# Local layers of a two-stage attention kernel: POOL clears before it makes tables, the gelu table is loaded ahead of its waits, TensorE runs matmuls of zeros in last-layer waits

## The chip, the cores and the metric

The kernel runs on the eight cores of one Trainium2 chip. Every core runs the same program on its own 256 of the 2048 tokens; nothing is exchanged between cores. The metric is the device time of one execution in microseconds (us), that of the slowest core. Each core has TensorE (PE, with its weight loads shown apart as PEld), VectorE (DVE), ScalarE (ACT), GpSimd (POOL) and SyncE (SP), which run their own instruction streams and meet at semaphores. In the last stage DMAs are issued by SP alone.

## What is computed

```python
h = _layernorm(x, axis=-1) * (1 + ca) + sa
x = x + ga * _L0_attn_ref(h, ...)          # causal attention, 16 heads of 64, 2048 tokens, rotary positions
h = _layernorm(x, axis=-1) * (1 + cb) + sb
x = x + gb * _L0_ffn_ref(h, ...)           # six local layers, below

for i in range(DEPTH):                     # DEPTH = 6
    x = attn_layer(shift_tokens(x), Wqkv[i], q_scale[i], k_scale[i], Wo[i]) + x
    x = ffn_layer(shift_tokens(x), ln_g[i], ln_b[i], W1[i], b1[i], W2[i], b2[i]) + x
# attn_layer: q, k l2-normalised and scaled, rotary with a decay, attention over the own
#             and the previous window of 32 tokens, output projection
def ffn_layer(x, g, bln, W1, b1, W2, b2):
    mu = x.mean(-1, keepdims=True)
    var = ((x - mu) ** 2).mean(-1, keepdims=True)
    xn = (x - mu) / jnp.sqrt(var + 1e-05) * g + bln
    a, gate = jnp.split(xn @ W1 + b1, 2, -1)
    return a * jax.nn.gelu(gate, approximate=False) @ W2 + b2
```

## The kernel before

There are three blocks. The first, `causal_attention`, is the causal attention over all 2048 tokens; it ends at about 525 us on the slowest core. The second, `windowed_layers`, holds the six local layers. The third, `write_out`, turns the result (L1510), copies it (L1516) and stores it (L1521). The change touches the second only.

A core computes its 256 tokens and the tokens ahead of them on which they depend, 480 places at the entry, fewer in each layer. A layer `l` has two spans of places, `s` = 0 (early, 66 to 240 places) and `s` = 1 (late, 192 places, two blocks of 96 queries), and two groups of eight heads, `g`. So a phase is `(l, s, g)`, and an item `j` is one block of queries in a phase. All data is kept transposed, with the 128 features in the partitions.

The order of all work is one list, `STEPS2`, made by `layers_steps()`: every engine goes through the same list and issues its own part of each step, in order. For an item the steps are `scores` (PE: the mask as a bf16 matmul, L1273, then 32-row products, L1281), `max` (DVE), `values` (PE L1255), `exp` (ACT), `divide` (DVE sums and inverts, POOL multiplies, L1136), two `turn` steps (PE transposes four heads each, L1293, ACT copies them to `probsT`, L1198) and `weigh` (PE L1306, ACT copies to `aoT`, L1190). Between them the list places the projections of later phases (`project` PE L1238 and DVE `parts` L1398, `squares` L1246, `rescale`) and, after a layer's second group, the pieces of the feed-forward part, one per place in the list: `output` (PE L1318, DVE adds to `xb`, L1438), `mean` (PE L1328, DVE `center` L1446, ACT `csquare` L1205), `variance` (PE L1334, ACT `rstd` L1209 and L1211), `normalise` (DVE L1454, L1464), three `gate` (PE L1344, DVE evictions to `gelu` and `hidden`, L1472), `gelu` (ACT L1216), `product` (DVE L1478) and `down` (PE L1353, DVE `xa`, L1485). The late span's projections of the next layer need the late span's `down`. At the very end, layer 5, the pieces of the late span have no other work beside them.

At the entry of the block DVE clears its constants and `xa[0]` and then gives `setup`, for which PE and ACT wait; ACT then loads the table for exp and ln (L1146). PE runs a `mean` over `x1T` (with `l` = None). DVE waits for `cleared` ahead of its whole list, thus ahead of the first `center`. POOL gives `cleared` after eight `make_tables` (L1102), read by `parts`, and four memsets (L1109); two casts follow (L1111, L1113), read by the first scores.

In ScalarE's step `gelu` the load of the gelu table is put by the compiler directly ahead of the activation, behind the waits for the three evictions of `gate`; the load back to exp and ln is written out behind it (L1217).

## Time and profile before

| | us |
|---|---|
| median of the 3 runs shown | 1246.99 |
| lowest and highest of them | 1186.94, 1272.62 |
| the profiled execution | 1188.36 |
| its span, slowest core (core 6) | 1186.6 |
| spans of the eight cores | 1171.5 to 1186.6 |
| busy: PE, DVE, ACT, POOL | 1002.7, 775.5, 524.5, 471.6 |

All timelines are of one profiled execution, on core 6 if nothing else is said; their times are from the first instruction of the program on that core. A row of a timeline gives start and length in us, engine, line, operation, what is written and read, the shape, the number of instructions merged into the row and, in brackets, how long the engine had been idle before it and what ended that. "PEclk" is the granted clock of TensorE as a share of 2.4 GHz; the rows show 1.00 or 0.50 and means of the two.

### The profile page before, as it was taken

What the parts mean: (1) busy time and instruction counts of PE and PEld (TensorE: products, weight loads), DVE (VectorE), ACT (ScalarE), POOL (GpSimd) and SP (SyncE); (2) the same over time, 40 slices, a digit from 0 to 9 for tenths busy, and PEclk for the clock granted to TensorE, in tenths of its full rate; (3) what the DMA queues carried; (4) which work ended last, traced back from release to release, by engine and by line L of the source; (5) the groups of instructions that cost most, each with busy time, mean ns of one, the idle gap of its engine ahead of it and who ended that gap; (6) DMA issues with size and microseconds to landing.
All of it is one profiled execution on the core that took longest, in us unless ns stands there. A gap on an engine that the chain in (4) does not pass through costs nothing. (4 is left out here: it accounts for less than half of the span.)

```text
span 1186.6 us, 17537 instructions; the slowest of 8 cores (1171.5 to 1186.6 us)
## 1 busy us (share of the span) xinstructions
PE 1002.7 (85%) x6120; PEld 670.9 (57%) x6120; DVE 775.5 (65%) x1131; ACT 524.5 (44%) x984; POOL 471.6 (40%) x406
## 2 busy tenths in 40 slices
PE   6649889988997899956898988989989989897885
PEld 3335446544554455524666766677667677675664
DVE  2756775668576757534763878487877777843642
ACT  3414344434443444423542665365565465633431
POOL 1204763376336735552432445243443443421210
PEclk9969999989998999986885999698998899966765
DMA  7164116312631254224000003002103103000000
GB/s 197 27 153 96 27 48 130 72 27 49 126 67 27 65 109 103 36 63 88 1 2 1 1 10 81 1 1 35 56 2 61 30 1 78 13 2 0 1 1 4
DMA packets 79302, 56.16 MB, mean 47 GB/s; under 512 B 56976, under 2 KB 66286, under 8 KB 76782
## 3 DMA queue, kind: packets, MB, share of 16 engines
q1 hardware_dynamic: 79216, 55.05, 21.0%
q8 instruction: 50, 0.82, 0.3%
q14 instruction: 36, 0.29, 0.1%
HBM read 23.44 MB, written 0.13 MB: 20 GB/s over the span
## 5 line engine op out<-in xcount | busy, mean ns | idle before, releaser
L425 ACT ACTIVATE pt<-ps 128x460 f32<-128x460 f32 (+3 forms) x256 | 129.6, 520 | 214.9 <-PE ps L558 139.1
L351 POOL TENSOR_TENSOR keysum<-pt,keysum 128x460 f32<-128x460 f32 (+3 forms) x148 | 167.6, 1132 | 115.9 <-ACT pt L425 106.4
L672 DVE TENSOR_REDUCE mpart<-ps 128x1 f32<-128x1024 f32 (+3 forms) x128 | 139.9, 1115 | 84.6 <-PE ps L532 76.2
L1136 POOL TENSOR_TENSOR probs<-probs,rden_l 96x1024 f32<-96x1024 f32 (+4 forms) x50 | 88.6, 1772 | 242.4 <-DVE rden_l L1429 242.3
L1127 POOL TENSOR_TENSOR rot<-parts 128x384 f32<-128x384 f32 (+6 forms) x96 | 103.2, 1080 | 157.3 <-DVE parts L1398 156.9
L557 PE MATMUL ps<-qx,kx 128*128 128x460 f32 (+3 forms) x256 | 115.6, 451 | 18.4 <-ACT qm L443 10.6
L1281 PE MATMUL ps<-qk 32*96 32x128 f32 (+4 forms) x1600 | 123.8, 302 | 0.0
L576 PE MATMUL ps<-pt,vv 128*64 128x460 f32 (+3 forms) x512 | 113.1, 554 | 0.0
L532 PE MATMUL ps<-kx,qx 128*128 128x512 f32 (+3 forms) x256 | 89.4, 435 | 26.5 <-DVE parts L653 9.9
L1281 PEld LDWEIGHTS ps<-qk 32*96 32x96 f32 (+4 forms) x1600 | 99.8, 174 | 20.5 <-issue 12.2
L1238 PE MATMUL ps<-xa,shared_a 128*128 128x224 f32 (+12 forms) x384 | 89.9, 369 | 22.4 <-DVE xa L1380 6.8
L1179 ACT ACTIVATE vb<-ps 128x512 f32<-128x512 f32 (+4 forms) x50 | 29.9, 597 | 156.0 <-PE ps L1255 155.8
L557 PEld LDWEIGHTS ps<-qx,kx 128*128 128x128 f32 x256 | 49.9, 195 | 79.1 <-issue 55.5
L558 PE MATMUL ps<-qm,km 66*128 66x460 f32 (+3 forms) x256 | 93.5, 365 | 0.0
L1238 PEld LDWEIGHTS ps<-xa,shared_a 128*128 128x128 f32 x384 | 69.3, 211 | 41.3 <-issue 12.9
L1246 PE MATMUL ps<-square,headones 128*128 128x224 f32 (+12 forms) x384 | 88.3, 357 | 3.2 <-ACT square L1153 2.2
L1415 DVE TENSOR_REDUCE negmax<-ps 96x8 f32<-96x1024 f32 (+4 forms) x50 | 55.6, 1113 | 43.8 <-PE ps L1281 43.8
L691 DVE TENSOR_TENSOR keysum<-pt,keysum 128x460 f32<-128x460 f32 (+2 forms) x76 | 71.7, 943 | 7.3 <-ACT pt L425 6.4
L1246 PEld LDWEIGHTS ps<-square,headones 128*128 128x128 f32 x384 | 68.0, 205 | 14.1 <-ACT square L1153 10.6
L1406 DVE SCALAR_TENSOR_TENSOR qk<-rnorm,rot 128x384 f32<-128x384 f32 (+6 forms) x96 | 73.6, 793 | 2.1 <-ACT rnorm L1166 1.8
L532 PEld LDWEIGHTS ps<-kx,qx 128*128 128x128 f32 x256 | 47.1, 202 | 48.5 <-issue 32.5
L1255 PE MATMUL ps<-wv_l,xa 128*128 128x512 f32 (+4 forms) x100 | 69.9, 787 | 0.0
(151 smaller groups left out, 1756.8 us busy)
## 6 DMA issues: line engine op xcount, KB each, us to landing
kx<-shared_a SPq DMA_DIRECT2D x24, 256.0 KB, 3.1
kx<-shared_b SPq DMA_DIRECT2D x24, 256.0 KB, 3.4
km<-shared_a SPq DMA_DIRECT2D x24, 256.0 KB, 4.0
shared_a<-in_Wqkv SPq DMA_DIRECT2D x24, 256.0 KB, 6.4
qx<-shared_c SPq DMA_DIRECT2D x64, 64.0 KB, 2.9
wv_l<-in_Wqkv SPq DMA_DIRECT2D x6, 512.0 KB, 6.3
wo_l<-in_Wo SPq DMA_DIRECT2D x6, 512.0 KB, 6.3
qm<-shared_c SPq DMA_DIRECT2D x32, 64.0 KB, 3.1
```

The lines of the kernel that those rows point to most:

```text
L351: nc.gpsimd.tensor_tensor(out, new, old, ALU.mult if first else ALU.add).then_inc(summed[False], 1)
L425: nc.scalar.activation(pt[:, (KB * n + kb) % PT_BUFFERS, q], score_bank(x)[:, q], ACT.Exp, scale=DH ** -0.5).then_inc(pt_ready, 1)
L532: mm = nc.tensor.matmul(slot(n)[:, c0 - k0:c1 - k0], qx[u][:, i * P:(i + 1) * P], kx[u][:, c0:c1], start=True, stop=c1 < keys)
L557: nc.tensor.matmul(bank[:, q0:CH], kx[u][:, keys], qx[u][:, q0:CH], start=True, stop=False)
L558: mm = nc.tensor.matmul(bank[:, q0:CH], km[u][:, keys], qm[u][:, q0:CH], start=False, stop=not own)
L576: nc.tensor.matmul(out_bank(h)[DH * half:DH * half + DH, q], vv[:, b, h % GROUP, :], pt[:, (KB * h + b) % PT_BUFFERS, q], start=b < 2, sto ...
L672: nc.vector.tensor_reduce(mpart[:, h % 2, i, k:k + 1], slot(n)[:, 0:k1 - k0], AX.X, ALU.max)\
L1127: nc.gpsimd.tensor_tensor(rot[:, u, :, 0:cols], parts[:, u, 0, :, 0:cols], parts[:, u, 1, ::-1, 0:cols], ALU.add).then_inc(added, 1)
L1136: nc.gpsimd.tensor_tensor(buf, buf, rden[0:queries, j % 2, :].unsqueeze(2) .to_broadcast([queries, HEADS_AT_ONCE, keys]), ALU.mult).then_i ...
L1238: mm = nc.tensor.matmul(halves(use)[:, f, :], wqk[:, l % 2, i % 2 * 2 + f, quad:quad + P], xa[l % 2][:, c0:c0 + cols], start=True, stop=True)
L1246: mm = nc.tensor.matmul(side(n["side"])[:, 0:cols], headones[:], square[:, tile_no(p, i) % TILE_BUFFERS, f, 0:cols], start=f == 0, stop=f ...
L1281: mm = nc.tensor.matmul(banks[0:queries, r, b, d, 0:keys], qk[row:row + HALF, p % PHASE_BUFFERS, 2 * d, f, q0:q0 + queries], qk[row:row + ...
```

## The change

POOL's four memsets, and with them `cleared`, move ahead of the eight `make_tables` of layer 0. A load of the gelu table is written ahead of the waits of the step `gelu`. A new tile `filler` (128 partitions x 192, bf16) is set to zero by DVE ahead of `setup`, and `keep_busy` issues matmuls of `identb2` with it, in layer 5 only, into the PSUM bank that the next real matmul writes with `start=True`: 36 ahead of the first `turn` of the last item, 8 ahead of the last `output`, and in the layer's both spans 6 ahead of `mean`, 7 ahead of `variance`, 14 ahead of the first `gate` and 14 ahead of `down`. They stand behind the wait for the bank and ahead of the wait for the data; where the two waits stood in the other order they are exchanged.

```diff
--- before.py
+++ after.py
@@ -31,6 +31,7 @@
 TINY = 1e-30
 NMOD = 6
 EXP_LN = "natural_log_exp_and_others"
+GELU_SET = "gelu_and_others"
 SA, CA, GA, SB, CB, GB = range(NMOD)
 
 OWN = N // NCORES
@@ -966,6 +967,7 @@
         maskq = sb("maskq", [BQ, 1 + len(BORDERS), BK])
         maskqb = sb("maskqb", [BQ, 1 + len(BORDERS), QUADS, BK], BF16)
         identb2 = sb("identb2", [P, P], BF16)
+        filler = sb("filler", [P, 2 * BQ], BF16)
         qk = sb("qk", [P, PHASE_BUFFERS, TILES, 2, SPAN_MAX + WIN])
         square = sb("square", [P, TILE_BUFFERS, 2, SPAN_MAX + WIN])
         logs = sb("logs", [P, SPAN_MAX + WIN])
@@ -1103,11 +1105,11 @@
                                         qkcols[:, l, 2 * role + f:2 * role + f + 1], -1.0 if turned_part and f else 1.0, ALU.mult, ALU.mult)\
                     .then_inc(tables_ready, 1)
 
-            for m in range(8):
-                make_tables(0, m)
             for x in (xa[1], xb, gelu, hidden):
                 ins = nc.gpsimd.memset(x[:], 0.0)
             ins.then_inc(cleared, 1)
+            for m in range(8):
+                make_tables(0, m)
             nc.gpsimd.tensor_copy(identb2[:], ident[:])
             gp.wait_ge(maskq_in, 16)
             nc.gpsimd.tensor_copy(maskqb[:], maskq[:].unsqueeze(2).to_broadcast([BQ, 1 + len(BORDERS), QUADS, BK]))\
@@ -1211,6 +1213,7 @@
                     nc.scalar.activation(rstd[:, 0:w], rstd[:, 0:w], ACT.Exp, scale=-0.5).then_inc(rstd_ready, 1)
                 elif kind == "gelu":
                     w = places(*args)[1]
+                    nc.scalar.preload_act_table_set(GELU_SET)
                     for use in range(n["pair"] - len(HID_TILES), n["pair"]):
                         act.wait_ge(pair_free[use % 2], use // 2 + 1)
                     nc.scalar.activation(gelu[:, :, 0:w], gelu[:, :, 0:w], ACT.Gelu).then_inc(gelu_ready, 1)
@@ -1218,6 +1221,12 @@
 
         @block.tensor
         def _(pe):
+            def keep_busy(l, bank, times):
+
+                if l == DEPTH - 1:
+                    for _ in range(times):
+                        nc.tensor.matmul(bank, identb2[:], filler[:, 0:bank.shape[1]], start=True, stop=True)
+
             pe.nop().then_inc(weighed, 3)
 
             pe.wait_ge(setup, 1)
@@ -1287,8 +1296,10 @@
                 elif kind == "turn":
                     j, f = args
                     _, queries, keys = block_cols(j)
+                    pe.wait_ge(probsT_ready, 2 * j + f + 1)
+                    if j == len(ITEMS2) - 1 and f == 0:
+                        keep_busy(DEPTH - 1, turned_bank[:, 0:2 * BQ], 36)
                     pe.wait_ge(divided, j + 1 + 2)
-                    pe.wait_ge(probsT_ready, 2 * j + f + 1)
                     for o in range(4):
                         mm = nc.tensor.transpose(turned_bank[0:keys, o * queries:(o + 1) * queries],
                                                  probs[0:queries, j % PROB_BUFFERS, 4 * f + o, 0:keys], ident[0:queries, 0:queries])
@@ -1312,8 +1323,10 @@
                     l, s, g = PHASES[p]
                     cols = places(l, s)[1]
                     last = max(j for j, item in enumerate(ITEMS2) if item[0] == p)
+                    wait_free(pe, side_free, n["side"])
+                    if p == len(PHASES) - 1:
+                        keep_busy(l, side(n["side"])[:, 0:2 * BQ], 8)
                     pe.wait_ge(aoT_ready, last + 1 + 1)
-                    wait_free(pe, side_free, n["side"])
                     for c in range(4):
                         mm = nc.tensor.matmul(side(n["side"])[:, 0:cols], wo[:, l % 2, 4 * g + c, :], aoT[:, g, c, 0:cols],
                                               start=c == 0, stop=c == 3)
@@ -1321,25 +1334,28 @@
                 elif kind == "mean":
                     l, s = args
                     c0, w = places(l, s)
+                    wait_free(pe, side_free, n["side"])
+                    keep_busy(l, side(n["side"])[:, 0:2 * BQ], 6)
                     if l is not None:
 
                         pe.wait_ge(xb_ready, n["output"])
-                    wait_free(pe, side_free, n["side"])
                     nc.tensor.matmul(side(n["side"])[:, 0:w], means[:], x1T if l is None else xb[:, WIN + c0:WIN + c0 + w],
                                      start=True, stop=True).then_inc(side_full, 1)
                 elif kind == "variance":
                     w = places(*args)[1]
                     wait_free(pe, side_free, n["side"])
+                    keep_busy(args[0], side(n["side"])[:, 0:2 * BQ], 7)
                     pe.wait_ge(csquare_ready, n["ln"] + 1)
                     nc.tensor.matmul(side(n["side"])[:, 0:w], means[:], csquare[:, 0:w], start=True, stop=True).then_inc(side_full, 1)
                 elif kind == "gate":
                     l, s, m = args
                     f0, rows = HID_TILES[m]
                     use, w = n["pair"], places(l, s)[1]
+                    wait_pair_free(pe, use)
                     if m == 0:
+                        keep_busy(l, ps[:, 0 if w > HALF_BANK else use % 2, 0:2 * BQ], 14)
                         pe.wait_ge(xn_ready, n["ln"] + 1)
                         wait_weights(pe, ffn_in, FF_DMAS, l)
-                    wait_pair_free(pe, use)
                     for r, out in ((1, right), (0, left)):
                         mm = nc.tensor.matmul(out(use)[0:rows, :], w1[:, l % 2, r * HID + f0:r * HID + f0 + rows], xn[:, 0:w],
                                               start=True, stop=True)
@@ -1347,8 +1363,9 @@
                 elif kind == "down":
                     l, s = args
                     w = places(l, s)[1]
+                    wait_free(pe, side_free, n["side"])
+                    keep_busy(l, side(n["side"])[:, 0:2 * BQ], 14)
                     pe.wait_ge(hidden_ready, n["gelu"])
-                    wait_free(pe, side_free, n["side"])
                     for m, (f0, rows) in enumerate(HID_TILES):
                         mm = nc.tensor.matmul(side(n["side"])[:, 0:w], w2[0:rows, l % 2, m, :], hidden[0:rows, m, 0:w],
                                               start=m == 0, stop=m == len(HID_TILES) - 1)
@@ -1363,6 +1380,7 @@
             v.wait_ge(ones_cleared, 1)
             for r in range(GROUP):
                 nc.vector.memset(headones[HALF * r:HALF * r + HALF, HALF * r:HALF * r + HALF], 1.0)
+            nc.vector.memset(filler[:], 0.0)
             nc.vector.memset(lncols[:, 0:1], EPS)
             nc.vector.memset(lncols[:, 1:2], 2.0 ** -63)
             nc.vector.memset(lncols[:, 2:3], NORM_SHIFT / 2 * float(np.log(2.0)))
```

## Rows read from the trace of the kernel before

**Rows 1.** Spans of cores 2 and 6, and each one's mean granted clock

```profile
core 2: 1175.1 us, clock 0.887
...
core 6: 1186.6 us, clock 0.881
```

**Rows 2.** Timeline of core 6 at the entry of the local layers

```profile
525.29 0.17 DVE L1361 MEMSET means<- 128x128 f32 x1 [0.69 <-PEq L172]
525.30 5.36 POOL L1102 TENSOR_SCALAR shared_b<-shared_c,qkcols 128x512 f32<-128x512 f32 x8 [8.31 <-POOLq L172]
...
526.84 1.07 PE L1328 MATMUL ps<-x1T,means 128*128 128x480 f32 x2 [2.98 <-DVE xa L1369]
...
530.60 0.53 POOL L1109 MEMSET xa<- 128x513 f32 x1
...
532.17 0.70 POOL L1109 MEMSET hidden<- 128x720 f32 x1
...
533.08 0.66 DVE L1446 TENSOR_TENSOR center<-x1T,ps 128x480 f32<-128x480 f32 x1 [6.29 <-POOL hidden L1109]
...
542.57 1.22 DVE L1398 TENSOR_TENSOR parts<-ps,shared_b 128x480 f32<-128x480 f32 x2 [2.74 <-ACT square L1153]
```

**Rows 3.** The gelu line's total idle time (us, times), then its last timeline rows

```profile
  DVE hidden L1472: 12.6, 2
...
1175.76 1.28 ACT L1216 ACT_TABLE_LOAD   x1 [5.94 <-DVE hidden L1472]
1177.05 0.68 ACT L1216 ACTIVATE gelu<-gelu 128x576 f32<-128x576 f32 x1
```

**Rows 4.** Stretches of core 6: length, busy PE, PEld, DVE, ACT, POOL, PEclk, DMA

```profile
1125.40:1149.00 23.60, 23.13 (x139) 17.06 (x139) 12.41 (x19) 8.75 (x17) 3.79 (x2) 0.50 0.01 2
...
1156.00:1183.00 27.00, 15.71 (x70) 11.89 (x68) 6.58 (x16) 6.35 (x10) 0.00 (x0) 0.50 0.00 0
```

**Rows 5.** Core 2: two rows of its timeline, then a stretch as above

```profile
1118.83 0.69 PE L1328 MATMUL ps<-xb,means 128*128 128x66 f32 x2 [1.38 <-DVE xb L1380]
...
1144.38 0.90 PE L1293 MATMUL ps<-ident,probs 96*128 96x96 f32 x4 [3.50 <-POOL probs L1136]
...
1132.20:1142.30 10.10, 8.14 (x81) 6.09 (x80) 8.04 (x14) 6.56 (x10) 1.89 (x1) 1.00 0.01 2
```

**Rows 6.** Timeline of core 6 from the last layer's early mean to its last down

```profile
1125.62 0.69 PE L1328 MATMUL ps<-xb,means 128*128 128x66 f32 x2 [1.38 <-DVE xb L1380]
...
1151.71 0.49 ACT L1198 ACTIVATE probsT<-ps 128x384 f32<-128x384 f32 x1 [1.17 <-PE ps L1293]
...
1155.72 0.69 PE L1293 MATMUL ps<-ident,probs 96*128 96x96 f32 x4 [4.05 <-POOL probs L1136]
...
1160.12 1.54 PE L1306 MATMUL ps<-probsT,vb 128*64 128x96 f32 x16 [0.68 <-ACT aoT_l L1190]
...
1162.24 2.93 PE L1318 MATMUL ps<-aoT_l,wo_l 128*128 128x192 f32 x8 [0.58 <-ACT aoT_l L1190]
...
1165.98 1.01 PE L1328 MATMUL ps<-xb,means 128*128 128x192 f32 x2 [0.82 <-DVE xb L1438]
...
1167.98 0.98 PE L1334 MATMUL ps<-csquare,means 128*128 128x192 f32 x2 [0.99 <-ACT csquare L1205]
...
1170.67 4.21 PE L1344 MATMUL ps<-xn,w 128*128 128x192 f32 x12 [1.72 <-DVE xn L1464]
...
1178.58 2.29 PE L1353 MATMUL ps<-hidden,w 128*128 128x192 f32 x6 [3.70 <-DVE hidden L1478]
```

**Rows 7.** Timeline of core 6, an output group at full clock

```profile
1149.85 1.49 PE L1318 MATMUL ps<-aoT_l,wo_l 128*128 128x192 f32 x8
```

**Rows 8.** Timeline of core 6, mask and scores at full clock

```profile
1117.82 0.39 PE L1273 MATMUL ps<-maskqb,identb 96*96 96x256 bf16 x2
1118.13 1.12 PE L1281 MATMUL ps<-qk 32*96 32x128 f32 x16
```

**Rows 9.** Group by line and shape: busy us, mean ns, idle before and releaser

```profile
L1454 DVE TENSOR_TENSOR center<-center,rstd_l 128x192 f32<-128x192 f32 x6 | 6.3, 1042 | 5.8 <-ACT rstd_l L1211 5.8
```

## The prediction

> **What bounds the kernel now.** I read the page first. The profiled execution took 1188.36 us, of which 1186.6 us is the span of the slowest core, core 6 [rows 1], and 1.8 us lies around it. Then I read its busy table by slices, where the granted clock of TensorE falls at the entry of the local layers and over the last 130 us. The change touches only the second block, from about 525 us on, so the view that matters is the timeline of core 6 in three places: the entry, the two gelus for which ScalarE had sat idle, and the last layer. The view of the cores came next [rows 1]: core 2 runs the same program and ends 11.5 us sooner. It is used below as an experiment that the trace already holds, because the two cores differ in the granted clock of TensorE.
>
> At the entry the chain is mean, center, csquare, variance, normalise, first projection. DVE's center starts 5.2 us after the mean matmul ended, and what ended its wait was POOL's last memset, which stood behind eight table instructions [rows 2]. At the two gelus ScalarE had stood idle, then a table load of 1.28 us ran between the last eviction and the gelu [rows 3]. In the last layer TensorE ran at half its clock (1.2 of 2.4 GHz) from 1125.4 to 1149 us and again from 1156 us to the end [rows 4], while the chain went back and forth between PE, DVE and ACT, so that each matmul group lies on it at its slow length [rows 6].
>
> **The change, part by part.** POOL first. The four memsets take 2.27 us, from 530.60 to 532.87 (the last is shown), the eight tables 5.36 us [rows 2]. Moved to the front, the memsets end at 525.30 + 2.27 = 527.57 us, before the mean matmul's end at 527.91. Center then starts at about 527.95 instead of 533.08: 5.1 us. The tables now end near 533.0; their reader, the first `parts`, starts at 542.57 us [rows 2], 537.4 after the shift, so 4 us cover them. The two casts behind them end where they ended, and their reader, the first scores, stands behind the projections of a whole phase. POOL issues no DMA here, and SP's queue is not touched. The weights stay on SP's queue, asked for from the block's start, and the first of them are read by the values step some 17 us behind the first projection, so I cost them at nothing; if they came late, part of the 5.1 us would be lost there. The new memset of `filler` stands ahead of `setup`, for which PE's mean waits; by the row of a memset of about that size it costs 0.17 us [rows 2], I take 0.15. Behind that, DVE's center times rstd (both operands in SBUF) will now run beside POOL's tables and casts. The same operation at 192 columns takes 1042 ns on average over six [rows 9]; a DVE operation of 480 columns with one operand in PSUM took 0.66 [rows 2]. Bounds 0 and 1.0 us, I take 0.5. Sum 5.1 - 0.15 - 0.5 = 4.5 us.
>
> The Trainium skill, "SBUF — State Buffer", section "Who interferes with whom", says that a DVE instruction with two SBUF inputs contends with a GpSimd instruction that reads SBUF, the loser blocking fully; the difference in [rows 9] agrees. It speaks against this reordering; without it the sum would be 5.0 us here instead of 4.5.
>
> Gelu table. There are twelve gelus, and each has one load of 1283 ns. ScalarE waited ahead of only two of them, 12.6 us together [rows 3]; the other ten loads followed another ScalarE instruction closely, so that the load cannot start earlier. For the two (the last is shown, the other ends layer 4) the whole load moves under the wait. Both are on the chain, since PE waits 3.70 us for the product behind the last one [rows 6], and as long behind the other. Gain 2 x 1.28 = 2.6 us. Nothing else on ScalarE is queued between load and gelu.
>
> The Trainium skill, "ScalarE: Activation LUTs", section "What ACT_TABLE_LOAD costs", puts a switch at about 2.66 us, a drain of 1.38 us included. By that the part would bring 5.3 us. The trace differs: the gelu starts 1.29 us after the load did [rows 3], so no drain lies on this path, and the sum keeps 2.6.
>
> Matmuls of zeros. The trace has no such instruction. The nearest are bf16 matmuls of 256 columns: two at full clock take 0.31 us to the start of the next group, 0.155 each, weight load included [rows 8]. Scaled to 192 columns that is 0.116 us, the upper price. The lower is the densest group near it, sixteen matmuls of 128 columns in 1.12 us, 0.07 each [rows 8]. I take 0.09 us at full clock, the middle, and twice that, 0.18 (0.23 at most), at half.
>
> The places in the tail: 36 may start when the previous `probsT` is done, 1152.20 us, and the divide lets PE go on at 1155.72. That is 3.5 us for 36 x 0.09 = 3.2: free. The eight ahead of output take 0.72 against an idle time of 0.58 (+0.15), six ahead of mean 0.54 against 0.82, seven ahead of variance 0.63 against 0.99, fourteen ahead of gate 1.26 against 1.72, fourteen ahead of down 1.26 against 3.70 - 1.28 = 2.42: free [rows 6]. What they are worth is the clock. If it stays full from 1152 us on, the tail's groups shrink as [rows 7] shows against [rows 6]: output 2.93 to 1.49 (1.44), a ratio of 0.51. At that ratio down (2.29) gives 1.1, the two weighs (1.55 each), less some overlap, 1.3, mean and variance (1.01 and 0.98), with the part of them that is not clocked, 0.4 each, the turns 0.6. Gate is 4.98 us from its start to the last eviction and becomes bound by DVE's evictions, 0.83 a tile: about 3.1, saving 1.9. The last transposes give 0.2. Sum 7.3 with roundings, less 0.15: 7.1 us.
>
> The last layer's first half: 41 zeros there. The gap of 1.38 us ahead of its mean takes the six; the other 35 stand in a stream where PE is busy 23.1 of 23.6 us [rows 4], so they cost 35 x 0.09 = 3.2 us at full clock, 6.3 at half. The clock's worth comes from core 2. From the mean to the last block's first turn it needs 1144.38 - 1118.83 = 25.55 us, core 6 needs 1155.72 - 1125.62 = 30.10, and core 2 had full clock for 10.1 us of it [rows 5, 6]. So 14.65 us of half clock became 10.1. The other 9.2 us in the same proportion become 6.4: together 4.55 + 2.9 = 7.4 us. On both cores the clock fell right around the gap ahead of that mean, which is where the first six zeros go. I take it that they hold it: 7.4 - 3.2 = 4.2 us.
>
> Sum: 4.5 + 2.6 + 7.1 + 4.2 = 18.4 us, 1188.4 - 18.4 = 1170 us. This is for an execution like the profiled one. Of the three runs shown, one (1186.94) agrees with it; the median, 1246.99, is 59 us above, and I do not forecast that kind of run.
>
> **The rivals.** (a) The zeros do not count as work for the clock, or too little: the one on the other side, slower than before. Then at 0.18 to 0.23 us each the tail pays output 0.9 to 1.3, mean and variance 0.5 to 1.2, gate 0.8 to 1.5, down 0.1 to 0.8, 2.3 to 4.8 in all, and the first half 6.3 to 8.1. That is 8.6 to 12.9 against 7.1 gained by the other two parts: 1190 to 1194 us. It decides as soon as the clock stays half over both stretches. For it: between 1125 and 1149 us PE was 98% busy [rows 4] and the clock stayed half, so being busy alone does not raise it. Against it: the zeros use all 128 rows and columns of the array, while what filled that stretch were largely matmuls of 32 rows.
>
> (b) The clock holds in the tail only. The first half pays 6.3 and gains nothing: 1188.4 - 4.5 - 2.6 - 7.1 + 6.3 = 1180 us. For it: core 2's clock rose in the middle and fell again within 10 us.
>
> (c) Everything holds and the shift of 4.5 us also lands well. Of the 11.5 us by which core 2 ends before core 6 [rows 1], 4.55 are the last layer's; the other 7 were lost on core 6 earlier, by where its clock fell. If 4 to 7 of them come back, and half of the 35 zeros vanish in waits for DVE (1.6 us), this gives 1161 to 1165 us. Against it: the time is that of the slowest of eight cores, which need only be unlucky on one.
>
> **How the numbers follow.** Forecast 0.5 (its own range 1165 to 1177), (a) 0.08, (b) 0.18, (c) 0.24. The range 1159 to 1186 holds (b), (c) and the forecast and leaves out most of (a). The line of 2%, about what a measurement of this kernel can tell from no change, is at 1164.6: most of (c) and a little of the forecast lie under it, 0.28. Slower by over 2% would need 1212; only mishaps that I do not see give it, 0.02. Within 2%: 0.70.
>
> **What would show it.** Center at the mean's end plus 0.05 us, with 5 us less from block start to first projection; if not, POOL's new order was not what held it. Both gelus 0.1 us behind their eviction. In the tail a granted clock of 1.00 from the last turn to down, output near 1.5 us, and 22 to 23 us from the last block's first turn to the end instead of 30.9. From mean to that turn 26 us instead of 30.1. A tail at 0.50 with zeros of 0.2 us apiece would make the prediction wrong by (a), a first half at 0.50 by (b).

## The result and the profile after

| | before | after |
|---|---|---|
| median of all executions, us | 1192.04 (6) | 1176.88 (6) |
| lowest, us | 1186.94 | 1166.57 |
| the profiled execution, us | 1188.36 | 1166.57 |
| its slowest core | core 6, 1186.6 | core 4, 1164.8 |

The ratio of after to before is 0.9878, with a 95% interval of 0.9842 to 0.9913: 1.2% less time, about 14.5 us of 1192. A second set on another chip gave 0.9869 (0.9854 to 0.9885). The forecast was 1170 us and "within 2%". Medians include a few disturbed executions; the ratios leave those out.

The view of the cores comes first here too. Each row gives the span of a core and its mean granted clock:

```profile
core 2: 1154.9 us, clock 0.909
...
core 4: 1164.8 us, clock 0.901
```

Against [rows 1] core 2 ends 20 us sooner, and the slowest core 21.8 us sooner. The core that is slowest has changed, so I cut every core's time at the same seven events: the block's first DVE instruction, the first projection, the first scores, the end of layer 4's last `down` (its `xa` written), the last layer's early `mean`, the first `turn` of the last item, the end. The table gives the six stretches between them, and ahead of them the time up to the block's start, for each profiled execution's slowest core, in us:

| stretch | before, core 6 | after, core 4 | difference | forecast |
|---|---|---|---|---|
| up to the block's start | 525.3 | 520.5 | -4.8 | 0 |
| block's start to first projection | 14.64 | 10.97 | -3.7 | -4.5 |
| projection to first scores | 13.3 | 13.7 | +0.4 | 0 |
| scores to the end of layer 4's `down` | 536.1 | 539.1 | +3.1 | -1.3 |
| from there to the last layer's early mean | 36.35 | 35.25 | -1.1 | 0 |
| mean to the last item's first turn | 30.10 | 22.67 | -7.4 | -4.2 |
| that turn to the end | 30.86 | 22.57 | -8.3 | -8.4 |

The long stretch, from the first scores to the end of layer 4's `down`, and the three behind it are these on core 4 (columns as in [rows 4]):

```profile
545.18:1084.30 539.12, 480.11 (x3864) 368.96 (x3864) 379.56 (x610) 274.07 (x538) 197.95 (x170) 0.86 0.10 21
1084.30:1119.55 35.25, 30.41 (x207) 24.98 (x207) 23.19 (x37) 15.68 (x33) 10.98 (x9) 0.82 0.00 1
1119.55:1142.22 22.67, 21.07 (x230) 17.55 (x230) 14.67 (x25) 10.41 (x18) 5.70 (x3) 1.00 0.01 2
1142.22:1164.79 22.57, 13.61 (x121) 11.00 (x121) 6.91 (x17) 6.35 (x10) 0.00 (x0) 0.94 0.02 7
```

The clock column reads 1.00 and 0.94 where before it was 0.50 over most of both stretches [rows 4]; the 0.94 falls only behind the last `down`, where the output is stored. Seven of the eight cores look like this, within 0.05 us. The eighth, core 1, lost its clock for a while in the early half and once more in the tail:

```profile
1112.17:1138.05 25.88, 24.27 (x230) 19.66 (x230) 14.76 (x25) 10.32 (x18) 5.71 (x3) 0.87 0.01 2
1138.05:1162.41 24.36, 15.38 (x121) 12.47 (x121) 6.91 (x17) 6.37 (x10) 0.00 (x0) 0.84 0.02 6
```

The tail on core 4, as its timeline has it, answers to [rows 6] and [rows 3]:

```profile
1138.75 3.15 PE L1228 MATMUL ps<-filler,identb 128*128 128x192 bf16 x36 [0.58 <-ACT probsT L1200]
1142.22 0.55 PE L1304 MATMUL ps<-ident,probs 96*128 96x96 f32 x4 [0.32 <-POOL probs L1138]
...
1146.87 1.55 PE L1331 MATMUL ps<-aoT_l,wo_l 128*128 128x192 f32 x8
...
1149.23 0.59 PE L1342 MATMUL ps<-xb,means 128*128 128x192 f32 x2 [0.32 <-DVE xb L1456]
...
1152.18 1.28 ACT L1216 ACT_TABLE_LOAD   x1
...
1153.03 1.57 PE L1360 MATMUL ps<-xn,w 128*128 128x192 f32 x8 [0.56 <-DVE xn L1482]
...
1156.04 0.40 DVE L1490 TENSOR_SCALAR hidden<-ps,ffcols 85x192 f32<-85x192 f32 x1
...
1156.56 0.68 ACT L1219 ACTIVATE gelu<-gelu 128x576 f32<-128x576 f32 x1 [3.09 <-DVE hidden L1490]
...
1158.09 1.25 PE L1370 MATMUL ps<-hidden,w 128*128 128x192 f32 x6 [1.26 <-DVE hidden L1496]
```

The 36 zeros take 3.15 us, 0.0875 each, and end ahead of the product for which the turn waits. Output takes 1.55 us instead of 2.93, mean 0.59 instead of 1.01, down 1.25 instead of 2.29. From gate's start to its last eviction it is 3.41 us instead of 4.98. The gelu load (1152.18 to 1153.46) is over before the first eviction of gate, and the gelu starts 0.12 us after the last one.

The entry on the same core, against [rows 2]:

```profile
521.95 0.70 POOL L1109 MEMSET hidden<- 128x720 f32 x1
522.15 1.97 PE L1342 MATMUL ps<-x1T,means 128*128 128x480 f32 x2 [3.09 <-DVE xa L1387]
522.71 5.36 POOL L1104 TENSOR_SCALAR shared_b<-shared_c,qkcols 128x512 f32<-128x512 f32 x8
...
524.26 0.65 DVE L1464 TENSOR_TENSOR center<-x1T,ps 128x480 f32<-128x480 f32 x1 [2.17 <-PE ps L1342]
...
528.24 1.25 POOL L1115 CAST maskqb<-maskq 96x1280 bf16<-96x1280 f32 x1
...
529.00 1.00 DVE L1472 TENSOR_TENSOR center<-center,rstd_l 128x480 f32<-128x480 f32 x1 [4.08 <-ACT rstd_l L1213]
```

Center now waits for PE and no longer for POOL. The product with `rstd` lies beside POOL's cast and takes 1.00 us. In the trace of before, on core 6, it took 0.66 us, POOL being done by then:

```profile
537.81 0.66 DVE L1454 TENSOR_TENSOR center<-center,rstd_l 128x480 f32<-128x480 f32 x1 [4.08 <-ACT rstd_l L1211]
```

### The profile page after: what moved, and what is told of

Same layout as the page of the kernel before. It is cut to its first block and busy times, and to the rows that moved or that the text cites. A ratio compares the mean times of both kernels' runs of the same rounds, so it can differ in the third digit from the quotient of the medians.

```text
span 1164.8 us, 17782 instructions; the slowest of 8 cores (1154.2 to 1164.8 us)
## 1 busy us (share of the span) xinstructions
PE 997.3 (86%) x6246; PEld 670.0 (58%) x6246; DVE 776.7 (67%) x1132; ACT 524.3 (45%) x984; POOL 471.9 (41%) x406
## 5 line engine op out<-in xcount | busy, mean ns | idle before, releaser
L558 PE MATMUL ps<-qx,kx 128*128 128x460 f32 (+3 forms) x256 | 115.3, 450 | 18.4 <-ACT qm L444 9.9
L1290 PE MATMUL ps<-qk 32*96 32x128 f32 (+4 forms) x1600 | 120.8, 298 | 0.0
L1247 PE MATMUL ps<-xa,shared_a 128*128 128x224 f32 (+12 forms) x384 | 91.8, 376 | 22.8 <-DVE xa L1398 7.1
L533 PE MATMUL ps<-kx,qx 128*128 128x512 f32 (+3 forms) x256 | 88.9, 433 | 25.9 <-DMA km<-shared_a 9.8
L1290 PEld LDWEIGHTS ps<-qk 32*96 32x96 f32 (+4 forms) x1600 | 97.4, 171 | 19.8 <-issue 11.2
L1416 DVE TENSOR_TENSOR parts<-ps,shared_b 128x384 f32<-128x384 f32 (+7 forms) x96 | 50.3, 572 | 30.7 <-ACT square L1155 27.5
```

The source lines that it names most:

```text
L533: mm = nc.tensor.matmul(slot(n)[:, c0 - k0:c1 - k0], qx[u][:, i * P:(i + 1) * P], kx[u][:, c0:c1], start=True, stop=c1 < keys)
L558: nc.tensor.matmul(bank[:, q0:CH], kx[u][:, keys], qx[u][:, q0:CH], start=True, stop=False)
L1247: mm = nc.tensor.matmul(halves(use)[:, f, :], wqk[:, l % 2, i % 2 * 2 + f, quad:quad + P], xa[l % 2][:, c0:c0 + cols], start=True, stop=True)
L1290: mm = nc.tensor.matmul(banks[0:queries, r, b, d, 0:keys], qk[row:row + HALF, p % PHASE_BUFFERS, 2 * d, f, q0:q0 + queries], qk[row:row + ...
```

## The experiments

All are edits of the kernel after; ratios are to the kernel before on the same chip. What is forecast in them as "mean to turn" and "tail" are the last two stretches of the table above.

### Without the zeros

```diff
-                if l == DEPTH - 1:
+                if False:
```

> The changed kernel with no matmul of zeros issued; POOL's new order, the early gelu load and the filler tile stay. Theory H (the zeros hold TensorE's clock in the last layer, and that is worth about 16 us of the profiled 21.8): from block start to first projection stays 11.0 us; from the last layer's early mean to the last block's first turn returns to 25.6 or 30.1 us; the tail from that turn to the end to 30.9 - 1.3 = 29.6 us at a granted clock of 0.5 to 0.6. Time near 1182 us, ratio to before 0.993 to 0.998. Rival S (the shift by 5 us moved the places where the clock falls, and the zeros are carried along for nothing): both stretches stay near 22.7 us and the time stays at the changed kernel's, ratio 0.985 to 0.991.

Ratio 0.9944 (0.9917 to 0.9971), median 1180.85 us. Cores 1 and 7, stretches from the early mean:

```profile
1112.80:1136.38 23.58, 18.35 (x158) 13.98 (x159) 14.66 (x25) 10.21 (x18) 5.68 (x3) 0.84 0.01 2
```

```profile
1116.48:1145.63 29.15, 24.57 (x159) 18.50 (x159) 15.07 (x25) 10.22 (x18) 5.68 (x3) 0.64 0.01 1
1145.63:1174.73 29.10, 15.92 (x72) 12.25 (x72) 7.00 (x17) 6.36 (x10) 0.00 (x0) 0.56 0.01 5
```

On the time the zeros are thus worth about 0.7%: 0.9944 without them, 0.9878 and 0.9869 with them. The tail needs 28.9 to 29.1 us on all cores, so the zeros take 6.4 us out of it. The early half is the surprise: without any zeros it needs 23.6 us on five cores and 29.1 on three. In the kernel before it was 30.1 on five and 25.6 on three. What still sets this run apart from the kernel before is POOL's order, the exchanged waits and the early gelu loads, one of which lies in this half. Together they changed where the clock falls there, and on five cores left the zeros 0.9 us to gain (23.6 to 22.7). Which of them did it no run shows.

### Zeros in the late span only, and in the early half only

```diff
 # late only, ahead of mean, variance, gate and down alike
-                    keep_busy(l, side(n["side"])[:, 0:2 * BQ], 6)
+                    if s == 1:
+                        keep_busy(l, side(n["side"])[:, 0:2 * BQ], 6)
```

> The changed kernel with zeros only in the late span: 36 ahead of the last turn, 8 ahead of output, and the late mean, variance, gate and down. Theory H with two separate holds: the tail is 22.6 us as in the changed kernel, the stretch from the early mean to the last turn is 25.6 or 30.1 us at a clock of 0.6 to 0.7; ratio to before 0.990 to 0.994. Rival C (the tail holds its clock only if the stretch ahead of it did): the tail is 26 to 31 us too.

```diff
 # early only: the same four with s == 0; the 36 and the 8 out
-                        keep_busy(DEPTH - 1, turned_bank[:, 0:2 * BQ], 36)
+                        if False:
+                            keep_busy(DEPTH - 1, turned_bank[:, 0:2 * BQ], 36)
```

> The changed kernel with zeros only in the last layer's early span (6, 7, 14 and 14), none ahead of the last turn, the output or in the late span. Theory H: early mean to last turn 22.7 us as in the changed kernel, the tail back to 29.6 us because the idle time of 3.5 us ahead of the last turn and the short ones behind it let the clock fall; ratio to before 0.990 to 0.994. Rival C2 (a clock that was full for the whole stretch lasts through the tail by itself): tail 23 to 26 us.

Late only: 0.9898 (0.9864 to 0.9932). Early only: 0.9914 (0.9898 to 0.993). Without zeros it was 0.9944 on the same chip. First core 6 of late only, then core 3 of early only:

```profile
1115.89:1144.94 29.05, 27.70 (x195) 21.37 (x195) 15.07 (x25) 10.22 (x18) 5.68 (x3) 0.65 0.01 1
1144.94:1169.32 24.38, 15.41 (x121) 12.52 (x121) 6.91 (x17) 6.36 (x10) 0.00 (x0) 0.85 0.02 6
```

```profile
1113.13:1135.90 22.77, 17.93 (x194) 14.65 (x194) 14.67 (x25) 10.43 (x18) 5.70 (x3) 1.00 0.01 2
1135.90:1165.78 29.88, 16.66 (x72) 12.55 (x72) 7.00 (x17) 6.36 (x10) 0.00 (x0) 0.50 0.02 5
```

The two halves act largely apart. In late only the tail is 22.6 us on six cores, and the early half takes 23.5 us on the same six and 29.0 on the other two. In early only the early half is 22.8 us on seven cores and 26.0 on one, and the tail takes 28.9 to 30.0 on all. There is one link: the two cores that come out of a 29 us half need 24.4 us in the tail instead of 22.6. On core 3 of early only the clock is full up to the turn and 0.50 behind it; what had changed ahead of the turn is that the wait of 3.5 us for POOL's product stands empty. The early zeros are worth 6.4 us on the cores that would need 29 us, and 0.8 to 0.9 on the others.

### POOL's old order

```diff
+            for m in range(8):
+                make_tables(0, m)
             for x in (xa[1], xb, gelu, hidden):
                 ins = nc.gpsimd.memset(x[:], 0.0)
             ins.then_inc(cleared, 1)
-            for m in range(8):
-                make_tables(0, m)
```

> The changed kernel with POOL's tables ahead of its memsets, as before. If the new order is worth what the profile shows, block start to first projection is 14.6 to 14.8 us instead of 10.97, center waits for POOL's last memset again, and its product with rstd takes 0.66 us instead of 1.00. Time 3 to 4 us above the changed kernel, ratio to before 0.990 to 0.993. Rival: what follows absorbs it (the places where the clock falls), then the time is within 1.5 us of the changed kernel.

Ratio 0.9891 (0.9869 to 0.9914). The first projection comes 14.64 us behind the block's start on all eight cores, 10.97 in the kernel after: the part is worth 3.67 us there. On the time it can't be told from the 0.9878 and 0.9869 of the kernel after.

### The gelu load where it was

```diff
-                    nc.scalar.preload_act_table_set(GELU_SET)
```

> The changed kernel with the gelu table loaded by the compiler behind the waits, as before; zeros and POOL's new order stay. Theory G (the 1.28 us saved ahead of layer 4's last gelu also moved the places where the clock falls behind it): from layer 4's last down to the last layer's early mean 36.3 us instead of 35.2, the tail 22.6 + 1.3 = 23.9 us, early mean to last turn still near 22.7 because the zeros hold the clock. Rival (that stretch shrank for another reason, POOL's order or the zeros): it stays 35.2. Time 2.6 to 4 us above the changed kernel.

Ratio 0.9866 (0.9845 to 0.9887), the kernel after beside it 0.9869; medians 1171.55 and 1169.55. The time does not resolve it, the stretches do: the tail is 24.1 us on three cores and 24.5 to 24.7 on five, instead of 22.6. The long stretch takes 529.2, 532.8, 536.6 and 540.5 us on seven cores, where the kernel after has 528.0, 531.4, 535.5 and 539.1, 1.1 to 1.4 less each. The stretch behind it, up to the early mean, has no gelu in it and was not edited; it takes 36.1 to 36.3 us on five cores, as expected, but 34.9 on three, where the kernel after has 35.1 to 35.5. On core 5, the stretch ahead of the early mean and the tail:

```profile
1088.40:1124.50 36.10, 31.26 (x207) 25.40 (x207) 23.19 (x37) 15.78 (x33) 10.96 (x9) 0.79 0.00 1
...
1147.17:1171.80 24.63, 14.38 (x121) 11.39 (x121) 6.91 (x17) 6.36 (x10) 0.00 (x0) 0.86 0.02 6
```

and its timeline at the last gelu:

```profile
1161.49 1.28 ACT L1218 ACT_TABLE_LOAD   x1 [4.37 <-DVE hidden L1489]
1162.79 0.68 ACT L1218 ACTIVATE gelu<-gelu 128x576 f32<-128x576 f32 x1
...
1164.32 1.77 PE L1369 MATMUL ps<-hidden,w 128*128 128x192 f32 x6 [2.54 <-DVE hidden L1495]
```

The load is 1.28 us on the path. PE's wait ahead of `down` grows from 1.26 to 2.54 us by just that, the clock falls in it, and `down` takes 1.77 us instead of 1.25. So the load is worth 1.28 us plus 0.5 where it lets the clock fall.

### Other data instead of zeros

```diff
-            nc.vector.memset(filler[:], 0.0)
+            nc.vector.tensor_copy(filler[:], x1T[:, 0:2 * BQ])
```

> The changed kernel with filler holding a copy of activations instead of zeros; the products are overwritten as before, so the output does not change. If the clock's grant looks at the matmuls and not at their values, all stretches are those of the changed kernel (22.7 and 22.6 us) and the time is the same within 0.4%. If the values matter, the real data hold the clock more often (no core with 25.9 and 24.4 us), or cost more power and the time rises.

Ratio 0.9888 (0.9871 to 0.9906). Core 0:

```profile
1108.40:1131.07 22.67, 21.07 (x229) 17.53 (x229) 14.68 (x25) 10.41 (x18) 5.71 (x3) 1.00 0.01 2
1131.07:1153.65 22.58, 13.61 (x121) 11.00 (x121) 6.91 (x17) 6.35 (x10) 0.00 (x0) 0.96 0.02 7
```

These two stretches have the lengths of the kernel after to 0.01 us. Two of the eight cores have 25.9 and 24.3 us instead, as some cores have with zeros. So zeros or copied activations made no difference to the clock or to the price here. Only the entry is 0.1 to 0.2 us longer (11.1 to 11.2 us to the first projection): DVE's copy into `filler` takes 0.78 us where the clearing takes 0.14.

### Without the 36

```diff
-                        keep_busy(DEPTH - 1, turned_bank[:, 0:2 * BQ], 36)
+                        if False:
+                            keep_busy(DEPTH - 1, turned_bank[:, 0:2 * BQ], 36)
```

> The changed kernel without the 36 zeros ahead of the last turn; all others stay. Theory H (the idle time of 3.5 us ahead of that turn is where the clock is lost): the tail is 26 to 30 us with a clock of 0.6 to 0.9, the small groups behind being unable to bring it back at once. Rival (the short gaps are what matters): tail 22.6 to 23 us.

Ratio 0.9897 (0.9872 to 0.9923). Core 3, the tail:

```profile
1135.41:1161.79 26.38, 17.63 (x121) 14.45 (x121) 6.91 (x17) 6.36 (x10) 0.00 (x0) 0.76 0.02 6
```

Here the clock falls at the end of the one long wait and comes back about 10 us later. The tail is 26.4 us on six cores and 27.3 on two, so the 36 are worth 3.8 us and more (26.4 to 22.6), and they cost nothing. The others carry the rest of the 6.4 us: without any zeros the tail was 28.9 to 29.1.

### Only the six ahead of the early mean

```diff
 # the same for the 14 ahead of gate and of down
-                    keep_busy(args[0], side(n["side"])[:, 0:2 * BQ], 7)
+                    if args[1] == 1:
+                        keep_busy(args[0], side(n["side"])[:, 0:2 * BQ], 7)
```

> The changed kernel with only the six zeros ahead of the mean in the last layer's early span; the late span keeps all. The theory of the prediction (the six hold the clock, the other 35 cost 0.083 us each as the profile shows, 2.9 us at most): early mean to last turn 20 to 22 us, the tail 22.6, time 1 to 3 us below the changed kernel. Rival W (the 35 fill time in which PE would wait for DVE anyway, so they cost nothing): 22.5 to 22.7 us, same time. Rival N (the 35 are needed to keep the clock): 23.5 to 29 us on some cores.

Ratio 0.9888 (0.9847 to 0.9929). Cores 0 and 3, mean to turn:

```profile
1117.53:1137.89 20.36, 18.43 (x194) 14.82 (x195) 14.56 (x25) 10.31 (x18) 5.68 (x3) 1.00 0.00 1
...
1110.10:1133.62 23.52, 21.58 (x194) 16.95 (x194) 14.67 (x25) 10.31 (x18) 5.68 (x3) 0.85 0.01 2
```

Six cores need 20.36 us, two 23.5. Where the clock holds by the six alone, the other 35 zeros cost 22.67 - 20.36 = 2.3 us, 0.066 each; where it does not, the stretch is 0.85 us longer than the 22.67 that most cores have with all 41. But with all 41 the first half took 25.9 us on one core of the first profiled execution and on two of the second, and 24.4 us in the tail after it, while here no core needs more than 23.5 and 22.8. So what the 35 buy is not shown by these traces. The ratio does not tell the two kernels apart: its interval holds those of the kernel after, the slowest core here is the one with 539.0 us in the long stretch, and the slowest execution took 1179.1 us.

This trace holds a second finding. On core 2 the clock was full at the block's start, which it was on core 6 of the kernel before too [rows 2]:

```profile
526.65 1.07 PE L1342 MATMUL ps<-x1T,means 128*128 128x480 f32 x2 [3.09 <-DVE xa L1390]
...
532.60 1.90 DVE L1475 TENSOR_TENSOR center<-center,rstd_l 128x480 f32<-128x480 f32 x1 [4.08 <-ACT rstd_l L1213]
532.74 1.25 POOL L1115 CAST maskqb<-maskq 96x1280 bf16<-96x1280 f32 x1
```

The mean took 1.07 us instead of 1.97 and everything up to the product came 0.9 us sooner. The product then took 1.90 us instead of 1.00 and ended at 534.50, 0.51 us behind the cast's end (533.99). In the kernel after it ends at 530.00, 0.51 us behind the cast's end (529.49). The first projection is 10.97 us behind the block's start on both. So at the entry the bound is no longer PE or DVE but POOL: 9.1 us of memsets, tables and casts, behind which DVE's product can finish. On the cores with a half clock it holds the product up by 0.34 us only. The Trainium skill, "SBUF — State Buffer", section "Who interferes with whom", says that a DVE instruction with two SBUF inputs contends with a GpSimd instruction that reads SBUF, and that the loser blocks fully. The trace agrees: 1.24 of 1.90 us above the bare 0.66, for a cast of 1.25.

### Zeros in layer 4's late span too

```diff
-                if l == DEPTH - 1:
+                if l == DEPTH - 1 or l == DEPTH - 2 and late:
 # and ahead of mean, variance, gate, down: late = (s == 1)
```

> The changed kernel with the same zeros (6, 7, 14, 14) in layer 4's late span too, whose feed-forward chain also stands alone at half clock in 0.50 slices of the profile. If the clock can be held there, the stretch from layer 4's early down to its late down shrinks from 45.5 to 51.0 us to about 41 to 43, and the stretch behind it by 2 to 4 us more; time 5 to 8 us below the changed kernel. Rival (the clock is already down when the chain begins, so that zeros at half clock, 0.17 us each, only delay): the stretch is the same or 1 to 2 us longer.

Ratio 0.981 (0.9788 to 0.9831), the kernel after having 0.9878 and 0.9869. The interval of this run lies wholly below theirs. Core 5, first its stretch from layer 4's `down` to the mean, then layer 4's last gate and `down` in its timeline, and below them the same instructions of the kernel after on core 4:

```profile
1082.24:1115.39 33.15, 28.01 (x206) 22.26 (x206) 23.09 (x37) 15.91 (x33) 10.99 (x9) 0.90 0.01 1
```

```profile
1075.49 1.57 PE L1360 MATMUL ps<-xn,w 128*128 128x192 f32 x8 [1.35 <-DVE xn L1482]
...
1080.55 1.24 PE L1370 MATMUL ps<-hidden,w 128*128 128x192 f32 x6 [1.27 <-DVE hidden L1496]
```

```profile
1074.90 4.18 PE L1360 MATMUL ps<-xn,w 128*128 128x192 f32 x12 [2.48 <-issue]
...
1081.59 2.26 PE L1370 MATMUL ps<-hidden,w 128*128 128x192 f32 x6 [2.51 <-DVE hidden L1496]
```

Layer 4's last chain was at half clock in the kernel after, and the zeros mend it: down 2.26 to 1.24 us. From the end of layer 4's early `down` to that of its late one it is 42.7, 43.7 or 48.2 us, where the kernel after has 45.5, 46.5 or 51.0, 2.7 to 2.8 more each (and 42.4 on one core). The stretch behind goes from 35.2 to 33.15 on five cores and 34.3 on three. All eight cores then have 22.67 us from mean to turn. The tail is 22.6 to 23.4 us; up to the end of its `down` it is as long as in the kernel after.

### Zeros at the entry

```diff
+                    if args[0] is None:
+                        for _ in range(9):
+                            nc.tensor.matmul(side(n["side"])[:, 0:2 * BQ], filler[:, 0:P], filler[:], start=True, stop=True)
                     pe.wait_ge(csquare_ready, n["ln"] + 1)
 # and 30 of them ahead of the first projection
```

> The changed kernel with 9 zeros ahead of the entry's variance and 30 ahead of the first projection, where TensorE idles 1.5 and 3.8 us at half clock (weights: the zero tile itself). If they raise the clock, first projection to first scores shrinks from 13.5 to about 11 to 12 us, and the stretch behind may land on another of its lengths; block start to first projection stays 10.97 to 11.3. If they come too early or too few, all stays and at half clock (0.17 us each, 5.1 us for 30) the first projection is up to 1.3 us late.

Ratio 0.9862 (0.9846 to 0.9879). Core 1, projection to scores, and the timeline ahead of it:

```profile
534.80:546.11 11.31, 7.64 (x32) 5.78 (x33) 8.60 (x12) 6.21 (x12) 7.07 (x5) 1.00 0.84 191
```

```profile
527.30 1.65 PE L1352 MATMUL ps<-filler 128*128 128x192 bf16 x9
...
530.69 2.64 PE L1241 MATMUL ps<-filler 128*128 128x192 bf16 x30
...
531.63 1.25 POOL L1115 CAST maskqb<-maskq 96x1280 bf16<-96x1280 f32 x1
532.23 1.17 DVE L1477 TENSOR_TENSOR center<-center,rstd_l 128x480 f32<-128x480 f32 x1 [3.92 <-ACT rstd_l L1213]
```

The stretch of 12.2 to 13.8 us is 11.31 on all eight cores. The part ahead of it gains only 0.05 us (10.92), and the product again ends 0.52 us behind the cast: POOL is the bound there, as above. At half clock a matmul of zeros takes 1.65 / 9 = 0.18 us. The 2.2 us hardly reach the time (0.9862 against 0.9869 and 0.9878). In the profiled execution four of the eight cores fall into the 25.9 us form of the early half, and the long stretch takes up to 538.1 us.

### Both additions

```diff
 # the edits of the two runs before this one, together
-                if l == DEPTH - 1:
+                if l == DEPTH - 1 or l == DEPTH - 2 and late:
+                        if args[0] is None:
+                            for _ in range(9):
```

> Both additions together: zeros in layer 4's late span and at the entry, on top of the changed kernel. If each works by itself and they add, 6 to 10 us below the changed kernel, near 1160 us, ratio to before 0.978 to 0.983; if the stretch between them (first scores to layer 4) takes a random one of its lengths whatever is done at the entry, no more than the layer-4 part.

Ratio 0.9783 (0.9769 to 0.9798), median 1160.32 us against 1185.62: the best of all, and the only one clearly beyond 2%. Its cores and three stretches of the slowest, core 0:

```profile
core 0: 1156.9 us, clock 0.912
```

```profile
546.30:1078.22 531.92, 476.27 (x3905) 365.00 (x3905) 379.23 (x610) 273.61 (x538) 198.03 (x170) 0.88 0.10 21
1078.22:1111.38 33.16, 28.01 (x206) 22.26 (x207) 23.10 (x38) 15.89 (x33) 10.98 (x9) 0.90 0.01 1
1111.38:1134.05 22.67, 21.07 (x229) 17.53 (x229) 14.68 (x25) 10.42 (x18) 5.70 (x3) 1.00 0.01 2
```

All eight cores have 11.31, 22.67 and 22.6 to 22.85 us in the stretches that zeros guard, and the spans lie between 1146.3 and 1156.9.

## Why the prediction was right, and where it was not

The mechanism and the size were right within the range: 18.4 us were forecast, about 14.5 and 15.5 measured on two chips, and the profiled execution, against which the sum was made, took 1166.6 us where the sum said 1170. That this one came so near is in part luck, as shown below: two terms were mis-sized, a third was left out, and their errors partly cancel.

**POOL's order: 4.5 forecast, 3.67 measured.** Center waited for POOL, as the chain said, and no longer does. The sum took PE's mean from core 6, the one core with a full clock there (1.07 us in [rows 2]); on the other seven it is 1.97, so center starts at 524.26, 3.8 us behind the block's start, and not where the forecast put it. But that is not what holds the projection, as core 2 of the run with only the six shows. The step that failed is the price of DVE's product beside POOL: I took 0.5 us as a fixed price, and it is whatever is left of the cast, 0.34 us behind a mean at half clock and 1.24 behind one at full clock. The sum took the full clock and the small price together.

**Gelu load: 2.6 forecast, 1.28 at each of the two measured.** The run with the load where it was gives 1.1 to 1.4 us in the long stretch and 1.5 to 2.0 in the tail, where the clock falls too. The load ran under the wait and the gelu came 0.12 us behind its eviction.

**Tail: 7.1 and the gelu's 1.3, 8.4 in all; 8.3 measured.** Output 1.55 for 1.49 expected, down 1.25 for 1.1, gate to last eviction 3.41 for 3.1. The price of a zero was 0.0875 us where 0.09 stood, and the 36 were free. The total hit better than its split: without zeros the tail fell from 30.9 to 29.0 us, 1.9 where 1.3 stood, and the zeros brought 6.4 where 7.1 stood.

**The early half: 4.2 forecast, 7.4 measured on the slowest core.** This is the main step that failed. The worth of the clock was read from two cores of the kernel before as if the place where the clock falls were a property of that half. The run without zeros shows that it is not: without them, but with the rest of the change, the stretch is 23.6 us on five cores and 29.1 on three. The zeros themselves brought 0.9 or 6.4 us. Both terms of the sum were off: at full clock and with the six alone the stretch is 20.36 us, 9.7 less than 30.1, where 7.4 stood, and the 35 in the busy stream cost 2.3 and not 3.2. Nor do the six ahead of the mean hold the clock on every core (two of eight lose it, and with all 41 it is one of eight in the first profiled execution of the kernel after and two in the second).

**What the sum left out: the slowest core.** In the table the four stretches of the block that became shorter sum to 20.5 us, and the two that became longer take 3.5 of them back: 17.0. The time moved by 14.5 to 15.5. The profiled pair of slowest cores moved by 21.8 because core 6 of the kernel before also began its block 4.8 us later than core 4 of the kernel after, which the change does not touch. One of the shorter ones, the 1.1 us behind layer 4's `down`, the sum had put at nothing; it comes without zeros too, and goes on five cores when the gelu load is put back.

Where the rest went is seen in the stretch from the first scores to layer 4's end, in which no zeros stand and from which only the gelu load takes its 1.3 us. In the kernel before it is 532.9 to 533.1 us on six cores, 531.5 and 536.1 on the other two; in the kernel after it takes 528.0 to 528.6 us on four cores, 531.4 on two, 535.5 and 539.1 on the others, and the slowest core of both profiled executions is the one with 539. The two cores 6 and 4 of the kernel after show what differs; first core 6:

```profile
545.96:1073.99 528.03, 468.85 (x3864) 360.48 (x3864) 378.49 (x610) 273.61 (x538) 197.86 (x170) 0.88 0.10 21
```

Against core 4's row above, PE is busy 11.3 us less for the same 3864 matmuls, the clock is 0.88 instead of 0.86, and the other engines agree within 1.1 us: the 11.1 us are the clock.

Why a core falls into one length or another stays open. The traces hold a hint: the length goes with how long ahead of the first scores the granted clock had fallen. In the two profiled executions of the kernel after it is 528.0 to 528.1 us on eight cores where that was 1.03 to 1.13 us, 531.4 on two (0.98 to 1.00), 535.5 on one (1.15) and 539.1 to 539.2 on two (0.86 to 0.90). Core 1 of the first (0.94 us, 528.6 long) and two cores whose clock fell only behind the first scores (513.4 and 530.8) stand apart, and other runs have further exceptions. The start of a core's block differs by up to 5 us between the cores of the kernel before, and no run here set either moment on purpose, so that this is not shown as a cause.

Of the rivals, (a) fell with the tail's clock at 1.00, and (b) with the early half. The sum of (a) was also too small: at 0.18 to 0.23 us the 36 would take 6.5 to 8.3 us in a wait of 3.5, 3.0 to 4.8 us more than it counts, so that it meant about 1193 to 1199 us. The theory behind (c), that a shift can land well or badly, is what the runs bear out; in the change itself the early half landed well and the long stretch of the slowest core badly. Of the 7 us that (c) put down to the clock, though, 3.8 lay ahead of the block: core 6 began it at 525.29 us and core 2 at 521.46.

## What to carry to other kernels

Where the clock falls in a wait that ends a chain, matmuls of zeros are worth having if they fit inside the wait; there they cost nothing, and the one long wait brings the most (3.8 us of 36 matmuls here). In a busy stream they cost most of their length (0.066 of 0.0875 us each) and can only pay on the cores that would lose the clock. When the time is that of the slowest of eight cores, cut every core's time at the same events and look for stretches that come in several lengths: a gain of a few us elsewhere is easily hidden behind the longest. Zeros in layer 4's last chain and at the entry made those two stretches shorter on every core; in the long stretch itself they were not tried outside layer 4.

## What was not expected of the hardware

- The same work takes a few recurring lengths on whatever core and chip: 22.67 or 25.88 us from mean to turn (to 0.02 us), and mostly 528.0, 531.4, 535.4 or 539.1 in the long stretch (to 0.2 us) (others, from 513.4 to 540.5, came up too). The mean granted clock differs with them, and PE's busy time by as much as the length.
- A shift of 1.28 us ahead of a stretch changes its length though nothing in it is altered: with the gelu loads where they were, the one behind layer 4's `down` took 34.9 us on three cores and 36.1 to 36.3 on five, with the early loads 35.1 to 35.5. Without zeros, the early half took 23.6 us on five cores where it had been 30.1 on five; there POOL's order, the waits and one gelu load differed too.
- PE's busy share of a stretch did not tell its clock: 27.70 of 29.05 us busy at a mean clock of 0.65 in late only, 17.93 of 22.77 busy at 1.00 in early only.
- A DVE product with both operands in SBUF took 0.66 us alone and 1.00, 1.17 or 1.90 beside a POOL cast of 1.25. Wherever it met that cast it ended 0.51 to 0.52 us behind it, even where it had started 0.14 us ahead of it; where it started 0.02 us before the cast's end, with activations in `filler`, it took its bare 0.66.
